# A state-space and mixture-of-experts layer: softplus on VectorE, step times input made in the first stage, a fifth output product on GpSimd, two raw expert buffers

### What is the reference?

```python
# _L0_xattn_ref(hidden_states=ctx_1024, z=layernorm(x), ...)
x = jnp.einsum('bld,ed->bel', hidden_states, in_proj_w)
xc = conv(x)                                   # 4 taps, each channel by itself
x = silu(xc + conv_b[None, :, None])           # u
x_dbl = jnp.einsum('bdl,ed->bel', x, x_proj_w)
dt_low, Bm, Cm = jnp.split(x_dbl, [dt_rank, dt_rank + d_state], axis=1)   # 16, 16, 16
dt = jnp.einsum('brl,dr->bdl', dt_low, dt_proj_w)
dt = jax.nn.softplus(dt + dt_proj_b[None, :, None])                       # step size
A = -jnp.exp(A_log)
def step(state, inp):                          # 512 steps, 512 channels x 16 states
    d, b, c, u = inp
    dA = jnp.exp(d[..., None] * A)
    state = state * dA + (d * u)[..., None] * b[:, None, :]
    y = jnp.einsum('bdn,bn->bd', state, c)
    return (state, y)
y = y + D[None, :, None] * x
y = y * silu(z)
...
x = x + y                                      # then layernorm(x) goes into:
# _L0_ffn_ref: 16 experts of inner width 352, top 2 by softmax, and a shared expert of 704
gu = jnp.einsum('th,ehj->etj', x, w_gate_up)
h = _swiglu(gu, I)
y = jnp.einsum('eti,eih,te->th', h, w_down, combine)
y = y + _swiglu(x @ shared_gate_up, SI) @ shared_down
x = x + y
```

### Which lines change?

The softplus moves off GpSimd: VectorE now makes it in four passes a tile (`soft` two, `gap`, `total`), with the rounded sum and the difference kept in the PSUM bank of the tile. GpSimd multiplies step by input in the first stage (`products`), the result goes to a scratch and is loaded with step and input for each slot into one of two buffers; the product of before in the slots is gone. The order of TensorE, ScalarE and the queue in the first stage is new, with two buffers for the context and for u. GpSimd makes the products with C for five states (1, 5, 8, 10, 13) in place of four, in the same two buffers of states and of products. The raw gate and up weights have two buffers, and their second load waits for the routing tables, whose space it takes.

```diff
-POOL_N = (1, 5, 9, 13)
+POOL_GROUPS = ((1,), (5,), (8, 10), (13,))
+POOL_N = sum(POOL_GROUPS, ())
 DVE_N = tuple(n for n in range(NS) if n not in POOL_N)
-ORDER = (0, 2, 3, 1, 4, 6, 7, 5, 8, 10, 11, 9, 12, 14, 15, 13)
...
+EXPS_AT, SOFT_AT, LOGS_AT, GAP_AT, CLEAR_AT = (3, 4, 5, 6), (5, 6, 7, 8), 8, (10, 11, 12, 13), 10
...
+def in_same_buffer(at, ring, count):
+
+    return at + ring * ((count - 1 - at) // ring)
...
-        p_wm = psb("p_wm", [P, DT, L])
+        p_u.append(psb("p_u1", [P, DT, L]))
...
-        m_w = msb("m_w", [P, 1, L])
+        m_w = [msb("m_w0", [P, 1, L])]
         m_x = msb("m_x", [P, 2, TB, P])
...
+        m_w.append(msb("m_w1", [P, 1, L]))
...
+        raw = ExitStack()
+        e_gu1 = raw.enter_context(nc.sbuf_tensor("e_gu1", [P, KH, 2 * I], F32))
+        raw.close()
...
+        p_w = [Cs[:, NS - DT:NS, :]] * (B - 1) + [p_e[:]]
...
-        e_gu = sb("e_gu", [P, KH, 2 * I])
+        e_gu = [sb("e_gu0", [P, KH, 2 * I]), e_gu1]
...
+                sp.dma_start(m_w[par][:, 0, :], w_d[bass.ds(b, 1), :, q, :].rearrange("a p l -> p (a l)")).then_inc(w_loaded[par], 16)
...
+            sp.wait_ge(ctx_loaded, 16)
+            load_ctx(1)
...
+            bc_store(1)
+            sz_store(1)
             load_x(3)
-            dt_store(0)
-            sz_store(1)
-            u_store(1)
-            bc_store(1)
+            w_store(0)
...
-                    sp.wait_ge(w_ready, i)
+                    held(sp)
+                    sp.wait_ge(dbu_ready, i * NG)
...
-            load_gu(0)
+            load_gu(0, 0)
             load_dn(0)
             for q in range(1, TB):
                 xn_store((first + q, q))
             for f in range(first + 2, NT + 1):
                 out_store((f, f % TB))
...
-            def next_expert(e):
-                sp.wait_ge(gu_split, e)
-                held(sp)
-                load_gu(e)
+            def next_expert(e, ring):
+
+                if not (isinstance(e, int) and e == 1):
+                    sp.wait_ge(gu_split, e - 1)
+                    held(sp)
...
-            next_expert(1)
+            sp.wait_ge(tables_ready, 1)
+            next_expert(1, 1)
...
+            with sp.Fori(1, NE // 2) as r:
+                for ring in range(2):
+                    next_expert(r * 2 + ring, ring)
...
             def x_dbl(b):
-                pe.wait_ge(sz_ready, b * TB + TB)
...
-            def dt_in(b):
+            def dt_in(b, q):
                 pe.wait_ge(xd_copied, b + 1)
-                for q in range(DT):
-                    wait(pe, relu_added, (b - 1) * DT + q + 1)
...
+            for q in range(DT):
+                x_in(0, q)
+            x_in(1, 0)
...
+            for b in range(B - 1):
                 z_turn(b, 0)
+                x_dbl(b)
                 z_turn(b, 1)
-                if b < B - 1:
-                    x_in(b + 1, 0)
-                    x_in(b + 1, 1)
+                x_in(b + 1, 2)
+                dt_in(b, 0)
                 z_turn(b, 2)
                 z_turn(b, 3)
-                x_dbl(b)
-                dt_in(b)
+                dt_in(b, 1)
+                x_in(b + 1, 3)
+                dt_in(b, 2)
+                dt_in(b, 3)
+                if b < B - 2:
+                    x_in(b + 2, 0)
+                    x_in(b + 2, 1)
+            for q in range(TB):
+                z_turn(B - 1, q)
+            x_dbl(B - 1)
...
+            def conv_again(b, q):
+
+                act.wait_ge(u_ready, (b - 1) * DT + q + 1)
+                conv_first(b, q)
+
+            def silu_u(b):
+                wait(act, u_stored, (b - 1) * 16)
                 for q in range(DT):
                     act.wait_ge(conv_done, b * DT + q + 1)
-                    f(p_u[:, q, :], p_acc[:, q, :], ACT.Silu).then_inc(u_ready, 1)
+                    wait(act, w_made, (b - 2) * DT + q + 1)
+                    f(p_u[b % 2][:, q, :], p_acc[:, q, :], ACT.Silu).then_inc(u_ready, 1)
...
+            def xd_copy(b):
                 act.wait_ge(xd_ready, b + 1)
                 wait(act, bc_stored, b * 16)
                 f(p_xd[:], XDB[0:NX, :], ACT.Identity, bias=ident[0:NX, RK:RK + 1]).then_inc(xd_copied, 1)
 
             def exps(b, q):
                 act.wait_ge(dtp_ready, b * DT + q + 1)
-                wait(act, least_ready, (b - 1) * DT + q + 1)
+                wait(act, gap_ready, (b - 1) * DT + q + 1)
                 f(p_e[:, q, :], DTP[q][:], ACT.Abs).then_inc(abs_done, 1)
                 act.wait_ge(abs_done, b * DT + q + 1)
                 f(p_e[:, q, :], p_e[:, q, :], ACT.Exp, scale=-1.0).then_inc(e_ready, 1)
...
-            for b in range(B):
-                if b == 1:
+                    act.wait_ge(wm_ready, b * DT + q + 1)
+                    f(p_e[:, q, :], DTP[q][:], ACT.Ln, bias=1.0).then_inc(ln_ready, 1)
+
...
+            for q in range(DT):
+                conv_first(0, q)
+            for b in range(B - 1):
+                silu_u(b)
...
+                conv_again(b + 1, 1)
+                silu_z(b, 0)
+                xd_copy(b)
+                silu_z(b, 1)
+                conv_again(b + 1, 2)
+                silu_z(b, 2)
+                silu_z(b, 3)
+                if b == 0:
                     act.wait_ge(const_loaded, 16 * 7)
                     f(c_a[:], c_alog[:], ACT.Exp).then_inc(a_exp, 1)
-                for q in range(DT):
-                    conv_first(b, q)
-                    if b:
-                        exps(b - 1, q)
-                if b:
-                    logs(b - 1)
-                silus(b)
+                exps(b, 0)
+                conv_again(b + 1, 3)
+                for q in range(1, DT):
+                    exps(b, q)
+                logs(b)
+            for q in range(TB):
+                silu_z(B - 1, q)
+            silu_u(B - 1)
...
+                    if first and n == 1:
+                        xd_copy(B - 1)
+                    if first and n in EXPS_AT:
+                        exps(B - 1, EXPS_AT.index(n))
                     if first and n == LOGS_AT:
                         logs(B - 1)
...
-            def residues(b):
-
-                wait(pool, dt_stored, b * 16)
+            def products(b, q):
+                pool.wait_ge(dt_ready, b * DT + q + 1)
+                if b < B - 1:
+                    wait(pool, w_stored, b * 16)
+                g.tensor_tensor(p_w[b][:, q, :], p_dt[:, q, :], p_u[b % 2][:, q, :], ALU.mult).then_inc(w_made, 1)
+
+            normalise(0)
+            normalise(1)
+            for b in range(B - 1):
                 for q in range(DT):
-                    pool.wait_ge(e_ready, b * DT + q + 1)
-                    wait(pool, dt_ready, (b - 1) * DT + q + 1)
-                    g.tensor_scalar(p_wm[:, q, :], p_e[:, q, :], 1.0, 1.0, ALU.add, ALU.subtract).then_inc(wm_ready, 1)
-                    pool.wait_ge(wm_ready, b * DT + q + 1)
-                    g.tensor_tensor(p_dt[:, q, :], p_e[:, q, :], p_wm[:, q, :], ALU.subtract).then_inc(res_ready, 1)
-
-            def totals(b):
-
-                for q in range(DT):
-                    pool.wait_ge(relu_added, b * DT + q + 1)
-                    pool.wait_ge(least_ready, b * DT + q + 1)
-                    g.tensor_tensor(p_dt[:, q, :], p_dt[:, q, :], p_wm[:, q, :], ALU.add).then_inc(dt_ready, 1)
-
-            for b in range(B):
-                normalise(b)
-                if b:
-                    residues(b - 1)
-                    totals(b - 1)
+                    products(b, q)
...
-                pool.wait_ge(u_loaded[q % 2], b * 32 + (q // 2) * 16 + 16)
-                pool.wait_ge(d_loaded[q % 2], b * 32 + (q // 2) * 16 + 16)
-                if not (isinstance(i, int) and i == 0):
-                    pool.wait_ge(dbu_ready, i * NG)
-                g.tensor_tensor(m_w[:, 0, :], m_u[:, q % 2, :], m_dt[:, q % 2, :], ALU.mult).then_inc(w_ready, 1)
-                pool.wait_ge(w_ready, i + 1)
+                pool.wait_ge(w_loaded[q % 2], b * 32 + (q // 2) * 16 + 16)
...
-                        times_c(*((b, q - 1) if q else (b - 1, DT - 1)), POOL_N[gr])
+                        for n in POOL_GROUPS[gr]:
+                            times_c(*((b, q - 1) if q else (b - 1, DT - 1)), n)
...
-                    w = m_w[:, 0:1, :].to_broadcast([P, GRP, L])
+                    w = m_w[q % 2][:, 0:1, :].to_broadcast([P, GRP, L])
...
+                    if isinstance(b, int) and b == 0 and q == 2:
+                        products(B - 1, gr)
...
-                    j, m = (i, POOL_N[at - RING_P]) if at >= RING_P else (i - 1, POOL_N[at - RING_P + NP])
+                    j, m = (i, POOL_N[at - RING_P]) if at >= RING_P else (i - 1, POOL_N[in_same_buffer(at, RING_P, NP)])
...
-            def add_relu(b, q):
-
-                dve.wait_ge(res_ready, b * DT + q + 1)
-                v.scalar_tensor_tensor(p_dt[:, q, :], DTP[q][:], 0.0, p_dt[:, q, :], ALU.max, ALU.add).then_inc(relu_added, 1)
-
-            def least(b, q):
```

(150 more changed lines are left out.)

87 lines of the change are left out of this document (40 added, 47 removed).

### Where does the old version spend its time?

One profiled execution on the slowest core, in us unless ns is written; L12 is line 12 of the kernel. 1 busy time (PEld: TensorE's weight loads), 2 busy tenths in 40 slices (PEclk: granted clock), 3 DMA queues, 4 the chain that ended last, 5 costly groups with the idle time before them and its releaser, 6 DMA issues.

```text
span 1128.1 us, 16637 instructions
## 1 busy us (share of the span) xinstructions
PE 915.3 (81%) x4352; PEld 675.6 (60%) x4353; DVE 828.9 (73%) x1317; ACT 514.7 (46%) x959; POOL 828.0 (73%) x530
## 2 busy tenths in 40 slices
PE   5776524568888898888888989879999999887993
PEld 2222223455555655656555655457999998876992
DVE  5565569998999989998999723677888788989000
ACT  2656632444455545554455322113555554443541
POOL 3799998998888988888887111024889887776882
PEclk9887655678999999999899999989999999999997
DMA  4466642165123821265211140033686767585432
GB/s 138 170 245 253 246 146 71 57 223 206 48 66 108 314 77 61 74 236 211 67 54 47 39 143 36 10 115 115 153 227 165 216 169 219 144 225 134 74 56 38
DMA packets 69977, 152.06 MB, mean 135 GB/s; under 512 B 7585, under 2 KB 23969, under 8 KB 64306
## 3 DMA queue, kind: packets, MB, share of 16 engines
q1 hardware_dynamic: 59410, 126.97, 32.1%
q0 software_dynamic: 10528, 24.65, 11.5%
HBM read 112.80 MB, written 38.80 MB: 134 GB/s over the span
## 4 chain that ended last, share of the span: by engine, by line
PE 37%; DVE 26%; issue 13%; DMA 10%; POOL 7%; ACT 4%; DVEq 1%; SPq 1%; ACTq 0%; POOLq 0%
PE bank L644 10%; PE bank L663 6%; DMA e_gu<-in_wgu 5%; DVE bank L1306 5%; PE bank L590 5%; DVE e_gu_lo L1530 4%; DVE e_gu_hi L1529 4%; DVE gs L1320 4%; PE bank L748 3%; PE bank L750 3%; PE bank L749 3%; DVE bank L1522 3%; POOL p_wm L1089 2%; ACT bank L881 2%; PE bank L561 2%
## 5 line engine op out<-in xcount | busy, mean ns | idle before, releaser
L1127 POOL TENSOR_TENSOR dbu<-bcs,m_w 128x2048 f32<-128x2048 f32 x64 | 296.3, 4632 | 9.9 <-DVE bank L1306 9.2
L881 ACT ACTIVATE bank<-m_dt,c_a 128x512 f32<-128x512 f32 x256 | 170.3, 685 | 223.9 <-DVE gs L1320 223.8
L1306 DVE TENSOR_TENSOR_SCAN bank<-bank,dbu 128x512 f32<-128x512 f32 x192 | 230.8, 1219 | 37.6 <-ACT bank L881 31.0
L644 PE MATMUL bank<-ws_gu,f_xnT 128*128 128x352 f32 x576 | 205.2, 499 | 35.8 <-ACT f_hT L903 34.3
L590 PE MATMUL bank<-ident,gs 128*128 128x128 f32 x768 | 133.5, 315 | 57.0 <-DVE gs L1320 43.0
L590 PEld LDWEIGHTS bank<-ident,gs 128*128 128x128 f32 x768 | 104.7, 163 | 100.1 <-DVE gs L1320 70.9
L644 PEld LDWEIGHTS bank<-ws_gu,f_xnT 128*128 128x128 f32 x576 | 112.2, 207 | 87.3 <-ACT f_hT L903 35.5
L748 PE MATMUL bank<-e_gu_hi,e_xT_hi 128*128 x376 | 130.7, 348 | 12.3 <-DVEq L1541 11.9
L1320 DVE TENSOR_TENSOR gs<-bank,bcs 128x512 f32<-128x512 f32 x192 | 128.8, 672 | 0.0
L750 PE MATMUL bank<-e_gu_hi,e_xT_lo 128*128 x376 | 122.6, 326 | 0.0
L749 PE MATMUL bank<-e_gu_lo,e_xT_hi 128*128 x376 | 122.4, 325 | 0.0
(11 more groups left out here) (166 smaller groups left out, 1757.3 us busy)
## 6 DMA issues: line engine op xcount, KB each, us to landing
bcs<-bc_scratch SPq DMA_DIRECT2D x32, 1024.0 KB, 8.9
e_gu<-in_wgu SPq DMA_DIRECT2D x16, 1408.0 KB
e_dn<-in_wdn SPq DMA_DIRECT2D x16, 512.0 KB
out_rows<-xt SPq DMA_DIRECT2D x18, 256.0 KB, 2.1
p_x<-in_x SPq DMA_DIRECT2D x4, 1024.0 KB, 6.1
silu_z_scratch<-p_sz SPq DMA_DIRECT2D x4, 1024.0 KB, 6.1
u_scratch<-p_u SPq DMA_DIRECT2D x4, 1024.0 KB, 9.0
dt_scratch<-p_dt SPq DMA_DIRECT2D x4, 1024.0 KB, 3.9
```

The source lines that it names most:

```text
L644: last = mm(dst[:, 0:I], lhs[t], ws_gu[:, t, off:off + I], start=t == 0, stop=t == KH - 1)
L881: f(HS[k % RING_H][:], m_dt[:, q % 2, :], ACT.Exp, scale=c_a[:, q, n:n + 1]).then_inc(exp_done, 1)
L1127: g.tensor_tensor(part_, Bs[:, gr * GRP:(gr + 1) * GRP, :], w, ALU.mult).then_inc(dbu_ready, 1)
L1306: v.tensor_tensor_scan(to, h, dbu[:, n, :], 0.0, ALU.mult, ALU.add).then_inc(scan_done, 1)
```

### What were the times without the change?

| | |
|---|---|
| median of 3 runs | 1129.71 us (1128.91 to 1129.94) |
| profiled execution | 1129.78 us, span 1128.1 us |
| TensorE busy | 915.3 us (81%) |
| VectorE busy | 828.9 us (73%) |
| GpSimd busy | 828.0 us (73%) |
| ScalarE busy | 514.7 us (46%) |
| first scan of VectorE starts | 129.49 us |

### What was expected?

The prediction took GpSimd to pace the first stage, scans the later slots, and TensorE to limit the experts' gain. Gains of 24 + 7 + 11 + 8 = 50 us gave 1080 us, 8 times in 10 between 1060 and 1102.

### Did it help?

Faster: a run takes 2.8% less time than it did.

The kernel with the change takes 1097.13 us (1096.58 to 1099.27) beside 1129.31 us before on the same chip: a ratio of 0.972, 95% interval 0.9703 to 0.9737. It is faster by 32 us, where 50 were forecast; the time lies inside the range, above its middle.

A forecast was written before the change was run, and what follows sets the result against it.

The forecast's parts named there:

- The first stage: Stretch before the scans: with step-size work off GpSimd, the first scan comes near 105 us, not 129.5; gain 24 us.
- Four slots: First four scan slots: waits behind GpSimd mostly go, eight more passes fall on VectorE; gain about 7 us.
- Scans set the pace, so twelve slots gain about 0.9 each: Later slots: one product of 0.67 us leaves VectorE and GpSimd no longer waits for inputs; gain 11 us.
- The experts: Experts' stage: a second raw weight buffer wins only some of 13 us between 950 and 1042 us; gain 8 us.
- The rival: Slots: five products sharing two buffers stall VectorE 4 us in each of 16 slots; about 1144 us, slower given 0.06.

The follow-up runs named there:

- the mended kernel: The changed kernel, five products on GpSimd, with the last part of the shared expert's first up matmul one place earlier in TensorE's list: 1079.12 us, ratio 0.9568.

### Why the time was forecast on the right side, with the gain of the slots missed

**Main cause.** The kernel became 32 us faster mainly because the softplus left GpSimd, which had paced the first stage, and because the expert weights got a second raw buffer; the fifth product of a state with C on GpSimd won nothing. In the traces the start of the scans came 17.6 us earlier and the first slot took 13.2 us less, fifteen slots lost 8.7 us, the experts gained 8.5. With the kernel before and GpSimd's step-size passes cut to 64 columns, the first slot's end came 20.5 of those 30.8 us earlier; the other third lies in the rest of the change to this stage, which was not taken apart (that run kept the slow `min` pass told below, at 9.16 us). With one raw buffer in the changed kernel the time rose from 1097.1 to 1108.0 us.

That the time fell inside the range is in part luck. The forecast gave the first stage 24 us and it won 17.6; it gave the fifteen slots behind the first about 13 and they lost 8.7; the first slot, to which some 4 us of the forecast fell, won 13.2 and covered part of both misses.

**The first stage was right in kind and a size too large.** The forecast put the first scan at 105 us, right behind ScalarE's silus; it came at 111.9. The rounds were as forecast, VectorE's list of the third batch ending at 103.4 us. What was left out is GpSimd's tail behind it. Its timeline in the changed kernel, and VectorE's first scan:

```profile
102.40 4.95 POOL L1157 TENSOR_TENSOR bcs<-p_dt,p_u 128x512 f32<-128x512 f32 x4 [8.24 <-DMA w_scratch<-bcs]
107.31 9.03 POOL L1182 TENSOR_TENSOR dbu<-bcs,m_w 128x2048 f32<-128x2048 f32 x2
```

```profile
111.87 1.23 DVE L1376 TENSOR_TENSOR_SCAN bank<-bank,dbu 128x512 f32<-128x512 f32 x1 [8.43 <-POOL dbu L1182]
```

GpSimd first makes the third batch's four products of step and input (4.95 us), whose start the trace puts down to the store of the second batch's products to the scratch, and then the first dbu (4.6 us): 8.4 us in which VectorE stands still. An engine that is no longer full still delayed the scans by what stood in its list ahead of them.

**The first slot was better than forecast.** Four slots were to win 7 us; the first alone won 13.2. VectorE idled 12.6 us there before, the stalls of 5.9 and 5.0 us behind GpSimd among them, and 3.5 after. And a pass that looked cheap in the whole stage was dear once in this place: the softplus's `min` passes in VectorE's timeline from 130 to 184.7 us before, and the group of their counterpart from 112.5 to 153.9 us after (busy us, mean ns):

```profile
171.22 9.28 DVE L1275 TENSOR_TENSOR p_wm<-p_e,p_wm 128x512 f32<-128x512 f32 x1
...
181.55 0.90 DVE L1275 TENSOR_TENSOR p_wm<-p_e,p_wm 128x512 f32<-128x512 f32 x1
...
184.10 0.67 DVE L1275 TENSOR_TENSOR p_wm<-p_e,p_wm 128x512 f32<-128x512 f32 x1
```

```profile
L1334 DVE TENSOR_TENSOR bank<-p_e,bank 128x512 f32<-128x512 f32 x4 | 2.7, 671 | 0.0
```

One `min` pass took 9.28 us, beside a dbu, a product and a dbu that GpSimd made without a gap from 169.5 to 179.9 us; the two behind it took 0.90 and 0.67. Their counterpart that writes to PSUM takes 0.67 each time. So VectorE is busy 37.9 us there in place of 42.1, with more passes.

**The step that failed: "Scans set the pace, so twelve slots gain about 0.9 each".** It took one product with C, 0.67 us, off VectorE's list in each slot and counted on VectorE being the limit, as it was busy 28.4 of 31.3 us. The 3 us of idle time in each slot, put at nothing there, were the sign that it was not alone the limit: in the middle of a batch they were waits for TensorE and ScalarE in fixed places of the list. In the changed kernel such a slot has

- 2.0 us of waiting at the shared expert's product of gate and up, 0.5 before, because TensorE runs the last part of the shared expert's up matmul behind the sum of state 11, whose product VectorE makes immediately before. With that part one place earlier the kernel took 1079.1 us, and slots of 30.9 us became 28.8 to 29.2 in two of three batches (30.0 and 30.4 in the last, where TensorE's granted clock was 0.90 and 0.89 in place of 0.94 to 1.00);
- 1.08 us of waiting for ScalarE's exp at the scan of state 10, 0.41 before. ScalarE has six passes of the shared expert's gate between the exps of states 9 and 10. VectorE no longer makes the product of state 8 just ahead of that scan, so it gets there 0.67 us sooner and waits 0.67 us longer: the whole of the product that left it;
- no wait at the slot's start any more, 1.4 us before. The change had also put the shared expert's down matmuls two places ahead in TensorE's list, and that won it: with them back at their old places the kernel took 1113.2 us, and this wait was there again.

Sum: 28.5 busy and 2.6 waiting before, 27.7 busy and 3.2 waiting after, 31.1 and 30.9 us a slot. What left VectorE came back as waiting. The worth of the fifth product itself is nil: with the up matmul's last part moved so, four products on GpSimd took 1076.9 us and five took 1079.1, intervals that overlap; the 0.67 us of VectorE's work and the longer wait for the exp (0.41 us with four, 1.07 with five) cancel.

**The turn of a batch lost the 8.7 us.** The three slots at a batch's end took 8.7 us more than before: the first with a 3.0 us wait at the gate and up product, the second with a wait of 4.3 us ahead of the first scan of the next batch, the third with 2.0 and 1.7 us at these two places. With the up matmul mended the first is back at 28.5 us, but the second and third still took 33.2 and 31.3 us, 29.9 before, with 5.1 and 3.2 us ahead of that scan, for which the trace names no releaser; the exp that the scan reads had ended 4.3 us earlier in the longer one. Both stand where VectorE's list jumps back to the head of its loop over the batches. The wait there tended to be longer the busier the transfer engines were during it, with B and C of the next batch among other loads: 1.4 us both times before, at 29 and 18% busy; 4.3 us at 79% and 1.7 at 54% in the changed kernel; 5.1 us at 97% and 3.2 at 78% in the mended one. That the transfers cause it is not shown, as no run took them away, and what is waited for there stays open.

**The experts were forecast well.** 8 us were forecast from TensorE's idle time between 950 and 1042 us, not from the 27.8 us that VectorE waited for raw weights; 8.5 came. With one raw buffer TensorE waited 13.2 us for split weights, with two 1.9.

**The rival did not come true.** Five products in two buffers were to stall VectorE by 4 us a slot; its scans waited for GpSimd's products 2.7 us in the whole kernel, in two places.

### What carries over to other kernels?

When a term of a sum takes work off an engine, read its waits in that stretch first: an engine that idles a tenth of each round in fixed places has partners in the loop, and the work taken off can turn into waiting, as 0.67 us a slot did here. When the order in which one engine takes its inputs is changed, walk through every other item of its list that stands behind a fixed count of them, here the matmuls placed between the sums: one place in a list of ten cost 18 us. And test a part by undoing it in the mended kernel as well, since the fifth product looked different in each list and was worth nothing in the good one.

### What did the runs show of the hardware?

VectorE's `min` pass over 128x512, both inputs and the output in SBUF, took 1216 ns on average in the first stage before, beside a GpSimd that was nearly always busy, and 743 ns with the same width when GpSimd's passes there were cut to 64 columns:

```profile
L1275 DVE TENSOR_TENSOR p_wm<-p_e,p_wm 128x512 f32<-128x512 f32 x12 | 8.2, 743 | 0.0
```

In the first slot, where GpSimd works at full width in both runs, one such pass took 9.28 us before and 9.16 us with the cut passes, beside three GpSimd instructions in an unbroken row; in both it ended 0.6 us behind the last of them. The changed kernel's passes of the softplus, with PSUM on one side, took 0.67 to 0.70 us wherever they ran. The Trainium skill, page "SBUF — State Buffer", section "Who interferes with whom", says that VectorE and GpSimd contend for one shared pair of SBUF ports under an exclusive lock. These times agree with it.
